# A Flamingo block on eight cores: 16-bit value products, feed-forward per batch, fused layer norms, a half-wise second quantisation and new orders

## The chip, the cores and the metric

One Trainium2 chip, all eight of its cores, each with 4 of the 32 batches and all the weights; the cores don't talk to each other. The metric is the device time of the slowest core in microseconds. The engines are called PE (TensorE), DVE (VectorE), ACT (ScalarE), POOL (GpSimd) and SP (SyncE, which issues the transfers).

## The reference

Per batch there are 128 tokens of 256 features, 16 heads of 16 features and a hidden width of 1024:

```
h  = LN(x)
a1 = LN1(h  + MHA(h, h, h; tgt_mask))         # self-attention      "A"
a2 = LN2(a1 + MHA(a1, ctx, ctx; src_mask))    # cross-attention     "B"
f  = LN3(a2 + relu(a2 @ w1 + b1) @ w2 + b2)   # feed-forward        "C"
x1 = x + tanh(g_xattn) * f
y  = LN(x1)                                   # BitNet feed-forward "E"
g, u = bitlinear(y, w_gate), bitlinear(y, w_up)
out = x1 + tanh(g_ffn) * bitlinear(silu(g) * u, w_down)
```

`bitlinear` rounds each token's row to 8 bits by the row's largest absolute value, and the weights to -1, 0 or 1 by the mean absolute weight. All else is computed in fp32.

## The kernel before

A core's 4 batches are two groups (g = 0, 1) of two batches (b or k = 0, 1), so a group has 256 tokens. The program is cut into named steps, and for each engine a hand-written table, `ORDER`, lists the steps in the order in which that engine takes them: `0:B.W.1` is the output projection (W) of cross-attention (B) for batch 1 of group 0. An engine never goes past a step that waits. Semaphores join the engines, and the tables also decide which of the three PSUM lanes a step gets (`BANK`).

An attention unit is one batch of A or B. Its steps are: `smax` (the row maxima of the scores, four heads at a time: products on PE, reduction on DVE), `M` (the negated maxima transposed), `scores` in two halves of eight heads (L802 products, L804 adds the maxima, L797 the mask) into the one 1024-wide PSUM tile `st`, an exponential per half on ACT (L970) from `st` into `e32` (four buffers), `values` per half (L817: one fp32 product per head; its 128x128 operand is the exponentials, its 17 columns are the head's values and a one that sums the row), a division on DVE, `O` (transposes), `W` (output projection, L670; the residual and the statistics on DVE, L1165 and L1100 to L1110) and `N` (the layer norm's end). A layer norm goes through four engines' steps: DVE statistics, POOL power and shift (`power`, L1327 and L1330), ACT normalisation (`normalize`, L940), and POOL gain and bias (L1345, L1352).

C and E work on a whole group: `C.T`, four `C.F` steps (w1, 256 columns at a time, L670), `C.F2` per batch (w2, bias L682), `C.stats`, `C.apply`; then `E.norm`, `E.amax`, `E.quant`, `E.TQ` (L716), eight `E.GU.k.j` (gate for even j, up for odd; products L864, tanh on ACT L1010, two multiplications on DVE L1230 and L1235), `E.Q2.k` (the row's largest value over 1024, L1239, four small DVE operations, then ACT's rounding, L1000) and `E.DN.k.j` (transposes L870, evacuation L1014, down projection L874, output L1252).

At the start DVE clears four large tiles (`stk`, L1044) before its first layer norm statistics; later it clips the three quantised weight matrices (`set.clip`, L1088 and L1089). In PE's table both `C.F2` steps of group 0, the feed-forward of group 1 and all of E come after `1:B.W.1`, the last step of attention:

```
0:C.T 1:B.values.1.1 0:C.F.1 0:C.F.0 0:C.F.3 1:B.O.1 0:C.F.2 1:B.W.1 0:C.F2.0 0:C.F2.1
```

## Time and profile before

| | us |
|---|---|
| runs of the kernel before, median of 3 (lowest to highest) | 217.4 (216.93 to 218.61) |
| the profiled execution's own time | 218.75 |
| its span, first to last instruction of the slowest core (core 6) | 216.8 |
| spans of the eight cores | 212.8 to 216.8 |
| busy in the span: PE / DVE / ACT / POOL | 170.9 / 109.1 / 75.1 / 36.8 |

The rows come from one execution, of its slowest core; 1.95 us of the execution's own time lie outside the span. L numbers are lines of the kernel before. PE records overlap because matmuls are pipelined: what one costs is read from the distance of two starts, not from its own length. An fp32 product often shows as two records.

### The profile page before, as it was taken

How to read it: one execution, taken by the hardware profiler on the slowest of the kernel's cores; microseconds unless marked ns; L12 is line 12 of the kernel's file. 1: busy time of each engine (PE TensorE's matmuls, PEld its weight loads, DVE VectorE, ACT ScalarE, POOL GpSimd, SP SyncE). 2: the span in 40 equal slices, each digit the busy share in tenths (PEclk: the TensorE clock that was granted, in tenths of full speed). 3: DMA queues.
4: the chain of work that ended last, by engine and by line, in shares of the span. 5: the costliest groups of instructions: out<-in, count | busy, mean ns of one | idle time of the engine just before them, and what ended most of it. 6: DMA issues, size and time to landing. Idle time of an engine off the chain costs nothing.

```text
span 216.8 us, 3075 instructions; the slowest of 8 cores (212.8 to 216.8 us)
## 1 busy us (share of the span) xinstructions
PE 170.9 (79%) x1152; PEld 136.0 (63%) x1154; DVE 109.1 (50%) x266; ACT 75.1 (35%) x109; POOL 36.8 (17%) x75
## 2 busy tenths in 40 slices
PE   0059899899999997669899999999577598246583
PEld 0048686699889794359788899878454266231162
DVE  6832448745462333844454684231363775633850
ACT  2142422362292820262250254211325232453442
POOL 7294000000053030400000153105320002010000
PEclk9999999999699985997557599999999999855858
DMA  6725979799800099128100000000000000000001
GB/s 120 246 91 155 140 114 120 188 242 268 144 4 2 3 162 205 20 51 190 51 3 0 2 3 2 0 0 3 0 0 0 0 3 0 24 0 24 0 0 48
DMA packets 8022, 14.25 MB, mean 66 GB/s; under 512 B 1456, under 2 KB 6214, under 8 KB 7369
## 3 DMA queue, kind: packets, MB, share of 16 engines
q1 hardware_dynamic: 7398, 13.92, 29.7%
q10 hardware_dynamic: 611, 0.15, 0.4%
q8 instruction: 9, 0.15, 0.3%
q14 instruction: 4, 0.03, 0.1%
HBM read 9.34 MB, written 0.54 MB: 46 GB/s over the span
## 4 chain that ended last, share of the span: by engine, by line
PE 65%; DVE 16%; ACT 9%; issue 5%; POOL 4%; POOLq 0%; DVEq 0%; ACTq 0%
PE av L817 15%; PE lin_C L670 10%; PE lin_A L670 7%; PE lin_B L670 6%; PE st L802 4%; PE st L804 4%; PE smax L774 3%; POOL lrs L1327 2%; DVE lst L1100 2%; ACT late L940 2%; PE st L797 2%; DVE stk_Q L1044 2%; DVE late L1230 2%; PE smax L767 1%; PE smax L770 1%
## 5 line engine op out<-in xcount | busy, mean ns | idle before, releaser
L817 PE MATMUL av<-v_all,e 128*128 128x17 f32 x256 | 34.6, 280 | 0.0
L817 PEld LDWEIGHTS av<-v_all,e 128*128 128x128 f32 x256 | 34.4, 216 | 0.3
L1327 POOL TENSOR_TENSOR lrs<-lve,neghalf 128x1 f32<-128x1 f32 (+1 forms) x14 | 8.7, 619 | 139.7 <-DVE lve L1110 139.7
L802 PE MATMUL st<-stk_Q,stk_K 128*128 128x128 f16 x128 | 19.3, 236 | 2.7 <-ACT e L970 2.7
L802 PEld LDWEIGHTS st<-stk_Q,stk_K 128*128 128x128 f16 x128 | 13.9, 109 | 3.6 <-ACT e L970 3.3
L1134 DVE TENSOR_REDUCE nm_B<-smax 128x4 f32<-128x512 f32 x16 | 10.7, 687 | 8.7 <-PE smax L774 8.5
L774 PEld LDWEIGHTS smax<-stk_K,stk_Q 128*128 128x128 f16 x128 | 11.5, 110 | 5.8 <-issue 2.8
L774 PE MATMUL smax<-stk_K,stk_Q 128*128 128x128 f16 x128 | 14.4, 243 | 0.0
L710 PE MATMUL lin_A<-ident,h 128*128 128x128 f32 x16 | 3.0, 315 | 14.1 <-ACT h L940 13.4
L970 ACT ACTIVATE e<-st,xcol 128x1024 f32<-128x1024 f32 x8 | 8.9, 1113 | 13.7 <-PE st L804 13.7
L1134 DVE TENSOR_REDUCE nm_A<-smax 128x4 f32<-128x512 f32 x16 | 10.6, 686 | 5.4 <-PE smax L774 5.1
L710 PEld LDWEIGHTS lin_A<-ident,h 128*128 128x128 f32 x16 | 2.1, 165 | 14.3 <-issue 14.2
L970 ACT ACTIVATE e<-st 128x1024 f32<-128x1024 f32 x8 | 8.2, 1020 | 7.6 <-PE st L804 7.6
L804 PE MATMUL st<-mT_B,head_row 128*128 128x128 bf16 x64 | 10.4, 254 | 0.0
L1153 DVE RECIPROCAL rsum<-av 128x16 f32<-128x16 f32 x8 | 2.1, 256 | 15.4 <-PE av L817 15.4
L804 PE MATMUL st<-mT_A,head_row 128*128 128x128 bf16 x64 | 8.9, 219 | 0.0
L770 PE MATMUL smax<-xrow,huge_row 128*128 128x512 bf16 x16 | 7.8, 488 | 1.1 <-DVE nm_B L1134 1.1
L670 PE MATMUL lin_A<-hT_C,w 128*128 128x256 f32 x32 | 8.0, 380 | 0.0
L670 PE MATMUL lin_C<-hT_C,w 128*128 128x256 f32 x32 | 8.0, 380 | 0.0
L804 PEld LDWEIGHTS st<-mT_B,head_row 128*128 128x128 bf16 x64 | 7.4, 116 | 0.2
L804 PEld LDWEIGHTS st<-mT_A,head_row 128*128 128x128 bf16 x64 | 6.3, 98 | 1.9
L767 PE MATMUL smax<-mask_add,ident_huge 128*128 128x512 bf16 x16 | 6.5, 409 | 1.0 <-DVE nm_A L1134 1.0
(235 smaller groups left out, 363.9 us busy)
## 6 DMA issues: line engine op xcount, KB each, us to landing
w<-in_ff_w SPq DMA_DIRECT2D x2, 1024.0 KB, 8.0
late<-in_pairs SPq DMA_DIRECT2D x2, 512.0 KB, 6.3
stk_Q<-qk_AQ SPq DMA_DIRECT2D x8, 128.0 KB, 4.1
stk_K<-qk_AK SPq DMA_DIRECT2D x8, 128.0 KB, 4.7
late<-in_w_gate SPq DMA_DIRECT2D x1, 1024.0 KB, 5.9
late<-in_w_up SPq DMA_DIRECT2D x1, 1024.0 KB, 8.6
late<-in_w_down SPq DMA_DIRECT2D x1, 1024.0 KB, 12.7
stk_K<-qk_BK SPq DMA_DIRECT2D x8, 128.0 KB, 7.3
```

The costliest lines, as they stand in the source:

```text
L670: mm = eng.matmul(dst, lhs(k), rhs(k), start=(start and k == 0), stop=(end and k == n_k - 1))
L710: mm = eng.transpose(bank[:, at:at + P], src[:, b, c * P:(c + 1) * P], ident[:, :])
L767: eng.matmul(bank[:, :], ident_huge[:, :], mb.unsqueeze(1).to_broadcast([P, 4, P]), start=True, stop=True)
L770: eng.matmul(bank[:, :], huge_row[:, :], xrow[:, G * g + b:G * g + b + 1, :].to_broadcast([P, 4, P]), start=True, stop=True)
L774: mm = eng.matmul(bank[:, i * P:(i + 1) * P], stk[g, "Q"][:, h, tok], stk[g, "K"][:, h, tok], start=False, stop=True, skip_group_check=True)
L797: eng.matmul(st[:, k2 * 512:(k2 + 1) * 512], ident_huge[:, :], mbT.unsqueeze(1).to_broadcast([P, 4, P]), start=True, stop=True)
L802: eng.matmul(dst, stk[st_.g, "K"][:, h, tok], stk[st_.g, "Q"][:, h, tok], start=(s == "B"), stop=False, skip_group_check=True)
L804: mm = eng.matmul(dst, head_row[:, h, :], mT[s][:, b, :], start=False, stop=True, skip_group_check=True)
L817: mm = eng.matmul(av[:, h * VA:h * VA + VA], e32[:, (n - 1) % NE, i * P:(i + 1) * P], v[s][st_.g][:, b, h, :], start=True, stop=True, skip ...
L970: eng.activation(e32[:, (n - 1) % NE, :], st[:, :], ACT.Exp, scale=SCORE, bias=mask).then_inc(st_drained, 1)
L1134: eng.tensor_reduce(nm[s][:, b, 4 * part:4 * part + 4], smax[(turn - 1) % 2][:, :].rearrange("p (h k) -> p h k", h=4), AX_X, ALU.max, nega ...
L1327: eng.tensor_tensor(lrs[n][:, a:b], lve[n][:, a:b], neghalf[:, 0:b - a], ALU.pow).then_inc(ln_rstd[n], 1)
```

## The change

1. **Values in 16 bits.** The exponentials and the values are each split into a high and a low fp16 part. A head's product becomes three (high by high, high by low, low by high), 24 instead of 8 instructions in a half's program. ACT takes the exponential twice, in fp32 and in fp16, and only the second frees `st`; POOL subtracts the one from the other (128x1024, a new step `scores` on POOL); `e32` has two buffers instead of four, so an exponential waits for the subtraction two halves back. V, which DVE alone evacuated, leaves PSUM in two parts, by ACT (high) and by DVE (low).
2. **Layer norms.** The shift on POOL, ACT's normalisation and POOL's gain and bias go. In their place come two DVE operations in `N`: (x - mean) * gain, which doesn't need the power, and (that) * rstd + bias. The first layer norm (`Ap.N`) is one DVE operation per batch. In `C.apply` the second operation adds x plus bias, which POOL has summed ahead (`C.base`).
3. **C and E per batch.** Every step from `C.T` to `E.TQ` is one batch's. `C.F` has two steps per batch of four 128-column tiles.
4. **Second quantisation in halves.** A step `R` takes the first half's largest value early; ACT rounds two halves of 512, and each lets its own transposes start. `tanhg` has two buffers.
5. **Orders.** The clearing of `stk` becomes four DVE steps, `set.zero`, behind the first layer norms. On PE the whole feed-forward of group 0, its first `E.TQ`, its first four `E.GU` and the first feed-forward step of group 1's batch 0 come before `1:B.W.1`. Banks and the order of the loads are new too.

```diff
-        1:B.O.1 0:C.F.2 1:B.W.1 0:C.F2.0 0:C.F2.1 1:C.T 1:C.F.0 1:C.F.3 1:C.F.1 1:C.F.2 0:E.TQ
...
+        1:B.values.1.1 0:E.GU.0.3 1:C.F.0.1 1:B.O.1 1:C.F.0.0 1:B.W.1 1:C.F2.0 0:E.TQ.1 0:E.DN.0.0
...
-        1:A.N.0 1:A.W.1 1:A.N.1 0:B.W.0 0:B.N.0 0:B.W.1 0:B.N.1 1:B.W.0 1:B.W.1 1:B.N.0 1:B.N.1
...
+        0:A.scores.1.0 0:A.scores.1.1 0:C.base 0:A.W.0 1:A.scores.0.0 0:A.W.1 1:A.scores.0.1
...
-        e32 = sb("e32", [P, NE, 1024], F32)
+        e32 = sb("e32", [P, 2, 1024], F32)
+        ehi = sb("ehi", [P, NE, 1024], F16)
+        elo = sb("elo", [P, NE, 1024], F16)
...
                         eng.wait_ge(u_brow, 16)
                         eng.wait_ge(u_raw[8], 16)
-                    for j in range(2):
-                        f = 2 * st_.step[2] + j
-                        dst = bank[:, j * T:(j + 1) * T]
-                        bias(dst, "ff_b1", f * P, P, T)
-                        mm = products(dst, lambda c: w1[:, c, f * P:(f + 1) * P], lambda c: hT["C"][:, c, :],
-                                      DC, start=False)
+                    for j in range(4):
+                        f = 4 * st_.step[3] + j
+                        dst = bank[:, j * P:(j + 1) * P]
+                        bias(dst, "ff_b1", f * P, P, P)
+                        mm = products(dst, lambda c: w1[:, c, f * P:(f + 1) * P],
+                                      lambda c: hT["C"][:, c, b * P:(b + 1) * P], DC, start=False)
...
-                eng.wait_ge(st_drained, n)
+                eng.wait_ge(elo_ready, n)
                 for i in range(8):
                     h = 8 * hf + i
-                    mm = eng.matmul(av[:, h * VA:h * VA + VA], e32[:, (n - 1) % NE, i * P:(i + 1) * P],
-                                    v[s][st_.g][:, b, h, :], start=True, stop=True, skip_group_check=True)
+                    dst = av[:, h * VA:h * VA + VA]
+                    high_e, low_e = ehi[:, (n - 1) % NE, i * P:(i + 1) * P], elo[:, (n - 1) % NE, i * P:(i + 1) * P]
+                    eng.matmul(dst, high_e, vhi[s][st_.g][:, b, h, :], start=True, stop=False, skip_group_check=True)
+                    eng.matmul(av[:, h * VA:h * VA + DH], high_e, vlo[s][st_.g][:, b, h, :], start=False, stop=False,
+                               skip_group_check=True)
+                    mm = eng.matmul(dst, low_e, vhi[s][st_.g][:, b, h, :], start=False, stop=True, skip_group_check=True)
                 mm.then_inc(av_filled, 1)
...
-                    eng.wait_ge(q2_ready, G * st_.g + k + 1)
+                    eng.wait_ge(q2_ready, 2 * (G * st_.g + k) + j + 1)
...
                 if what == "scores":
                     n = count("scores", g, st_.step)
                     eng.wait_ge(st_filled, n)
-                    wait(eng, av_filled, n - NE)
+                    wait(eng, elo_ready, n - 2)
                     if (s, g, b, hf) == ("B", 0, 0, 0):
                         eng.wait_ge(u_dve, 6)
                     mask = xcol[:, G * g + b:G * g + b + 1] if s == "B" else 0.0
-                    eng.activation(e32[:, (n - 1) % NE, :], st[:, :], ACT.Exp, scale=SCORE, bias=mask).then_inc(st_drained, 1)
+                    eng.activation(e32[:, (n - 1) % 2, :], st[:, :], ACT.Exp, scale=SCORE, bias=mask)
+                    wait(eng, av_filled, n - NE)
+                    eng.activation(ehi[:, (n - 1) % NE, :], st[:, :], ACT.Exp, scale=SCORE, bias=mask).then_inc(st_drained, 1)
...
                 elif name == "Q2":
 
                     eng.wait_ge(scale2, G * g + k + 1)
-                    wait(eng, *(st_.full(("E", "DN", k - 1, 1)) if k else st_.full(("E", "DN", G - 1, 1), back=1)))
-                    eng.activation(q2m[:, :], z2[:, :], ACT.Identity, scale=s2[:, 0:1], bias=magic_col[:, 0:1]).then_inc(q2_ready, 1)
+                    for h in range(2):
+                        wait(eng, *(st_.full(("E", "DN", k - 1, h)) if k else st_.full(("E", "DN", G - 1, h), back=1)))
+                        eng.activation(q2m[:, h * 512:(h + 1) * 512], z2[:, h * 512:(h + 1) * 512], ACT.Identity,
+                                       scale=s2[:, 0:1], bias=magic_col[:, 0:1]).then_inc(q2_ready, 1)
...
 
-            for g in range(NG):
-                for t in "QK":
-                    eng.memset(stk[g, t][QROWS:P, :, :].rearrange("p h n -> p (h n)").bitcast(F32), 0.0).then_inc(u_zero, 1)
...
+                elif what == "zero":
+                    eng.memset(stk[n // 2, "QK"[n % 2]][QROWS:P, :, :].rearrange("p h n -> p (h n)").bitcast(F32),
+                               0.0).then_inc(u_zero, 1)
...
+                elif what == "N":
+
+                    n, nxt = LN_OF[s], NEXT[s]
+                    if g == 0 and b == 0:
+                        eng.wait_ge(u_ln, 16)
+                    eng.scalar_tensor_tensor(nrm[s][:, b, :], res[s][:, b, :], lmv[n][:, b, 0:1], lng[n][:, :], ALU.subtract,
+                                             ALU.mult).then_inc(ln_gain[n], 1)
...
+                        wait(eng, *st_.read(("C", "F2", b), back=1))
+                    eng.scalar_tensor_tensor(hin[nxt][g % 2][:, b, :], nrm[s][:, b, :], lrs[n][:, b:b + 1], lnb[n][:, :],
...
                 if kind == "apply":
 
-                    eng.wait_ge(ln_out[3], g + 1)
...
+                    eng.scalar_tensor_tensor(nrm["C"][:, k, :], res["C"][:, k, :], lmv[3][:, k, 0:1], lng[3][:, :],
+                                             ALU.subtract, ALU.mult).then_inc(ln_gain[3], 1)
+                    eng.wait_ge(ln_gain[3], v)
+                    eng.wait_ge(ln_rstd[3], v)
+                    eng.wait_ge(base_ready, 2 * g + 2)
+                    eng.scalar_tensor_tensor(x1[g][:, k, :], nrm["C"][:, k, :], lrs[3][:, k:k + 1], x_a[g][:, k, :],
+                                             ALU.mult, ALU.add).then_inc(ln_out[3], 1)
 
...
                 if kind == "norm":
 
-                    eng.wait_ge(x1_ready, g + 1)
-                    stats(4, g + 1, range(G), lambda i: x1[g][:, i, :])
-                if kind == "amax":
-
-                    eng.wait_ge(ln_out[4], g + 1)
+                    eng.wait_ge(ln_out[3], v)
+                    stats(4, v, range(k, k + 1), lambda i: x1[g][:, i, :])
+                    wait(eng, *st_.full(("E", "TQ", k), back=1))
+                    eng.tensor_scalar(h4[:, k, :], x1[g][:, k, :], lmv[4][:, k, 0:1], None, ALU.subtract).then_inc(ln_diff, 1)
+                    eng.wait_ge(ln_diff, v)
+                    eng.tensor_reduce(mx[:, k:k + 1], h4[:, k, :], AX_X, ALU.max, apply_absolute_value=True).then_inc(amax1, 1)
+                if kind == "quant":
+
+                    eng.wait_ge(amax1, v)
+                    eng.wait_ge(ln_rstd[4], v)
+                    eng.tensor_scalar(am1[:, k:k + 1], mx[:, k:k + 1], lrs[4][:, k:k + 1], 1e-5, ALU.mult, ALU.max).then_inc(q_small, 1)
+                    eng.wait_ge(q_small, 4 * v - 3)
+                    eng.reciprocal(s1[:, k:k + 1], am1[:, k:k + 1]).then_inc(q_small, 1)
+                    eng.wait_ge(q_small, 4 * v - 2)
+                    eng.tensor_scalar(c1[:, k:k + 1], s1[:, k:k + 1], lrs[4][:, k:k + 1], QMAX, ALU.mult, ALU.mult).then_inc(ln_out[4], 1)
                     if g == 0:
...
+                if kind == "R":
+
+                    eng.wait_ge(*st_.read(("E", "GU", k, 1)))
+                    eng.tensor_reduce(am2[:, 0:1], z2[:, 0:512], AX_X, ALU.max, apply_absolute_value=True).then_inc(amax2, 1)
+                    eng.wait_ge(amax2, 2 * v - 1)
+                    eng.wait_ge(q_small, 4 * v)
+                    eng.tensor_scalar(ta[:, :], am2[:, 0:1], kap[:, k:k + 1], 1e-5, ALU.mult, ALU.max).then_inc(small2, 1)
                 if kind == "Q2":
 
                     eng.wait_ge(*st_.read(("E", "GU", k, 3)))
-                    eng.tensor_reduce(am2[:, :], z2[:, :], AX_X, ALU.max, apply_absolute_value=True).then_inc(amax2, 1)
-                    eng.wait_ge(amax2, G * g + k + 1)
-                    eng.tensor_scalar(t2[:, :], am2[:, :], kap[:, k:k + 1], 1e-5, ALU.mult, ALU.max).then_inc(small2, 1)
-                    eng.wait_ge(small2, 3 * (G * g + k) + 1)
+                    eng.tensor_reduce(am2[:, 1:2], z2[:, 512:1024], AX_X, ALU.max, apply_absolute_value=True).then_inc(amax2, 1)
+                    eng.wait_ge(amax2, 2 * v)
+                    eng.wait_ge(small2, 4 * v - 3)
...
+                elif st_.step == ("Ap", "N"):
+                    eng.wait_ge(ln_rstd[0], st_.g + 1)
+                    for b in range(G):
+                        i_ = eng.tensor_scalar(hin["A"][st_.g][:, b, :], x_a[st_.g][:, b, :], lmv[0][:, b, 0:1],
+                                               lrs[0][:, b:b + 1], ALU.subtract, ALU.mult)
+                    i_.then_inc(ln_out[0], 1)
...
                 wait(eng, ln_out[n], value - (G if len(slots) == 1 else 1))
                 a, b = slots[0], slots[-1] + 1
                 eng.tensor_tensor(lrs[n][:, a:b], lve[n][:, a:b], neghalf[:, 0:b - a], ALU.pow).then_inc(ln_rstd[n], 1)
-                eng.wait_ge(ln_rstd[n], value)
-                for k in slots:
-                    i_ = eng.tensor_scalar(lsh[n][:, k:k + 1], lmv[n][:, k, 0:1], lrs[n][:, k:k + 1], -1.0, ALU.mult, ALU.mult)
-                i_.then_inc(ln_shift[n], 1)
-
             def unit_step(st_, s, what, b, hf=0):
 
                 g = st_.g
                 n = LN_OF[s]
-                if what == "W":
+                if what == "scores":
+                    k = count("scores", g, st_.step)
+                    eng.wait_ge(st_drained, k)
+                    wait(eng, av_filled, k - NE)
+                    eng.tensor_tensor(elo[:, (k - 1) % NE, :], e32[:, (k - 1) % 2, :], ehi[:, (k - 1) % NE, :],
+                                      ALU.subtract).then_inc(elo_ready, 1)
+                elif what == "W":
...
-                elif what == "N":
-
-                    nxt = NEXT[s]
-                    eng.wait_ge(ln_out[n], G * g + b + 1)
-                    if g == 0 and b == 0:
-                        eng.wait_ge(u_ln, 16)
-                    eng.tensor_tensor(nrm[s][:, b, :], nrm[s][:, b, :], lng[n][:, :], ALU.mult).then_inc(ln_gain[n], 1)
-                    eng.wait_ge(ln_gain[n], G * g + b + 1)
-                    if s == "A":
-                        wait(eng, *st_.read(("B", "W", b), back=2))
-                    else:
...
+                elif name == "base":
+                    eng.wait_ge(ln_out[0], st_.g + 1)
+                    eng.wait_ge(u_gain, 2)
+                    for b in range(G):
+                        eng.tensor_tensor(x_a[st_.g][:, b, :], x_a[st_.g][:, b, :], lnb[3][:, :], ALU.add).then_inc(base_ready, 1)
```

On POOL, behind the copy of the bias rows, before. `lrs` is the power's result, `lsh` the shift, `res_A` a self-attention unit's residual (gain), `h` the next stage's input (bias):

```order
L1327 TENSOR_TENSOR lrs<-lve,neghalf 128x2
L1330 TENSOR_SCALAR lsh<-lmv,lrs 128x1 x2
L1327 TENSOR_TENSOR lrs<-lve,neghalf 128x1
L1330 TENSOR_SCALAR lsh<-lmv,lrs 128x1
L1345 TENSOR_TENSOR res_A<-res_A,ln_all 128x256
L1352 TENSOR_TENSOR h<-res_A,ln_all 128x256
```

The same place on POOL in the changed kernel, where `elo` is the low part of the exponentials and `x` the block's input:

```order
L1377 TENSOR_TENSOR lrs<-lve,neghalf 128x2
L1386 TENSOR_TENSOR elo<-e,ehi 128x1024 x4
L1406 TENSOR_TENSOR x<-x,ln_all 128x256 x2
L1377 TENSOR_TENSOR lrs<-lve,neghalf 128x1
L1386 TENSOR_TENSOR elo<-e,ehi 128x1024
L1377 TENSOR_TENSOR lrs<-lve,neghalf 128x1
L1386 TENSOR_TENSOR elo<-e,ehi 128x1024 x2
```

Four subtractions of 128x1024 now stand between the first layer norm's power and that of the first attention unit, and one or two before each further power; the shifts, gains and biases are gone.

On PE, from the last output projection of attention (`w_BVO`), before. `brows` and `level` add a bias; `w` beside `late` is w2, `ident` transposes:

```order
L682 MATMUL lin_A<-brows,level 128x256
L670 MATMUL lin_A<-w_BVO,oT_B 128x256 x2
L682 MATMUL lin_B<-brows,level 128x256
L670 MATMUL lin_B<-w,late 128x256 x8
L682 MATMUL lin_C<-brows,level 128x256
L670 MATMUL lin_C<-w,late 128x256 x8
L710 MATMUL lin_B<-ident,h 128x128 x4
```

The same place on PE in the changed kernel; `wgT` and `wuT` are the gate and up weights, `q1T` the quantised rows:

```order
L699 MATMUL lin_C<-brows,level 128x256
L687 MATMUL lin_C<-w_BVO,oT_B 128x256 x2
L699 MATMUL lin_A<-brows,level 128x256
L687 MATMUL lin_A<-w,late 128x256 x8
L734 MATMUL lin_B<-ident,late 128x128 x2
L893 MATMUL lin_C<-ident,late 128x128 x4
L893 MATMUL lin_A<-ident,late 128x128 x4
L887 MATMUL lin_B<-wgT,q1T 128x512 x2
L722 MATMUL lin_A<-ident,h 128x128 x2
L887 MATMUL lin_C<-wuT,q1T 128x512 x2
L887 MATMUL lin_A<-wgT,q1T 128x512 x2
```

What follows the last projection is now one `F2` of group 1 (batch 0) and group 0's quantised feed-forward; both `F2` of group 0 stand ahead of it.

## Rows read from the trace of the kernel before

**Rows 1.** Head of the profile page.

```profile
span 216.8 us, 3075 instructions; the slowest of 8 cores (212.8 to 216.8 us)
```

**Rows 2.** Three stretches of the span: busy time of each engine (x instructions), granted PE clock.

```profile
0.00:13.40 13.40, 0.00 (x0) 0.01 (x1) 10.38 (x20) 3.21 (x5) 7.63 (x22) 1.00 0.57 149
13.40:145.20 131.80, 123.70 (x938) 104.67 (x938) 62.96 (x155) 47.16 (x66) 20.68 (x36) 0.88 0.43 89
145.20:216.80 71.60, 47.23 (x215) 31.30 (x216) 35.72 (x91) 24.69 (x38) 8.46 (x18) 0.85 0.02 8
```

**Rows 3.** The costliest groups on PE and ScalarE: busy us, mean ns | idle before, releaser.

```profile
L817 PE MATMUL av<-v_all,e 128*128 128x17 f32 x256 | 34.6, 280 | 0.0
...
L802 PE MATMUL st<-stk_Q,stk_K 128*128 128x128 f16 x128 | 19.3, 236 | 2.7 <-ACT e L970 2.7
...
L970 ACT ACTIVATE e<-st,xcol 128x1024 f32<-128x1024 f32 x8 | 8.9, 1113 | 13.7 <-PE st L804 13.7
...
L670 PE MATMUL lin_C<-w,late 128*128 128x256 f32 x32 | 7.2, 379 | 0.0
```

**Rows 4.** PE timeline from 43.9 us (self-attention): start us, duration us, line, operation.

```profile
43.90 0.22 PE L802 MATMUL st<-stk_Q,stk_K 128*128 128x128 f16 x1
...
44.35 1.91 PE L817 MATMUL av<-v_all,e 128*128 128x17 f32 x16
46.11 0.38 PE L767 MATMUL smax<-mask_add,ident_huge 128*128 128x512 bf16 x1
```

**Rows 5.** Groups on GpSimd by form: busy us, mean ns of one.

```profile
L1308 POOL CAST head_row<-head_pair 128x1024 bf16<-128x1024 f32 x2 | 2.1, 1057 | 0.1
...
L1345 POOL TENSOR_TENSOR res_A<-res_A,ln_all 128x256 f32<-128x256 f32 x4 | 2.9, 725 | 2.9 <-ACT res_A L940 2.9
...
L1285 POOL CAST identb<-ident 128x128 bf16<-128x128 f32 x1 | 0.3, 291 | 0.1
```

**Rows 6.** Timelines of VectorE (89 to 128 us) and GpSimd (127 us), one after the other.

```profile
89.65 0.63 DVE L1142 CAST nm_B<-nm_B 128x16 bf16<-128x16 f32 x1
...
97.28 0.17 DVE L1142 CAST nm_B<-nm_B 128x16 bf16<-128x16 f32 x1
...
126.37 1.79 DVE L1089 TENSOR_SCALAR wdT<-late 128x2048 bf16<-128x2048 f32 x1
...
127.16 1.59 POOL L1352 TENSOR_TENSOR h<-res_B,ln_all 128x256 f32<-128x256 f32 x1
```

**Rows 7.** Chain that ended last, 85.7 to 90.5 us: start us, duration us.

```profile
85.72 0.44 DVE res_A L1165
...
87.10 0.56 POOL lrs L1327
...
89.53 0.73 POOL h L1352
...
90.40 0.64 PE lin_A L710 x4
```

**Rows 8.** The same chain in the first 14 us, then GpSimd at 15.8 us.

```profile
7.64 1.76 DVE stk_K L1044
...
13.42 0.66 PE lin_A L710 x2
...
15.82 1.90 POOL L1318 COPY brows_qk<-brows 128x1024 f16<-128x1024 f16 x1
```

**Rows 9.** Groups on VectorE by form: busy us, mean ns of one.

```profile
L1230 DVE SCALAR_TENSOR_TENSOR late<-late,lin_C 128x512 f32<-128x512 f32 x4 | 2.8, 688 | 6.5 <-ACT late L1010 6.4
...
L1165 DVE TENSOR_TENSOR res_A<-lin_B,h 128x256 f32<-128x256 f32 x2 | 0.8, 425 | 0.8 <-PE lin_B L670 0.8
```

**Rows 10.** The chain that ended last, from 201 us to the end.

```profile
203.24 1.25 ACT late L1000
...
211.45 0.87 PE lin_B L870 x4
...
214.16 0.48 DVE late L1252
```

382 lines of the change are left out of this document (194 added, 188 removed).

## The prediction

> **What bounds the kernel now.** I read the head of the page first: a span of 216.8 us on the slowest core [rows 1]. Then the busy time by stretch [rows 2]. The reader is to see three regimes. Until 13.4 us PE has nothing. From 13.4 to 145.2 us PE is busy 123.7 of 131.8 us, while DVE has 63.0, ACT 47.2 and POOL 20.7: attention is bound by PE. From 145.2 us, when the last output projection is issued, PE is busy 47.2 of 71.6 and DVE 35.7: nothing is full, so the end is a chain that hops between engines. Third, the costliest groups [rows 3] and a stretch of PE's timeline [rows 4]: the fp32 value products are the dearest on PE, and PE waits for the exponential only 2.7 us in all. Last, the chain of waits in attention, at the start and at the end [rows 7, 8, 10].
>
> So the change is summed in two parts: when the last output projection ends (145.2 before), and what is left behind it (71.6 before).
>
> **Part one, up to the last output projection.**
>
> *Values.* Eight fp32 products of a half show as 16 records; the next step starts at 46.11, so they take 46.11 - 44.35 = 1.76 us, 0.11 a record [rows 4]. The eight 16-bit instructions between 43.90 and 44.35 take 0.45, 0.056 each [rows 4]. The operand that must be loaded is 128x128 in both, so I price the 24 new ones at 24 x 0.056 = 1.34. Sixteen halves save 16 x 0.42 = 6.7 us.
>
> *Feed-forward moved ahead.* Two `F2` at 7.2/2 = 3.6 [rows 3]; the feed-forward step of group 1's batch 0: eight tiles, each a bias of 0.056 and two fp32 products of two records at 0.11, 3.9; eight 512-column products at 4 x 0.056 = 0.22, 1.8; two sets of transposes, 0.4. Together 13.3 us more PE work before that point. It leaves part two.
>
> *Exponential and subtraction.* A half's chain before was scores, one exponential of 1.1 [rows 3], values. Now it is scores, two exponentials, a subtraction, values; `st` is held for 1.1 us longer. POOL has no such subtraction before. Lower bound: a cast of 128x1024 with one source, 1.06. Upper: four times the two-source 128x256, 4 x 0.725 = 2.9 [rows 5]. With a fixed part (0.29 for 128 columns against 1.06 for 1024 leaves 0.18) it is 0.18 + 4 x 0.545 = 2.36; I take that, since its nearest row is the two-source one. The added latency is 1.1 + 2.36 = 3.5 per half, 16 x 3.5 = 55 if all of it showed, nothing if the table always has other work. POOL has 16 x 2.36 = 38 us more, and loses the gains, the biases and the shifts, in about 130 us: it isn't full. PE's table puts between a half's scores and its values mostly one to four other steps, but several of those wait for `st` themselves. I take 5 us net, a little under a tenth of the upper end; the ends stay in the range.
>
> *DVE beside POOL.* A cast on DVE took 0.63 beside a POOL operation of 0.72, and 0.17 alone; a clip took 1.79 while POOL's bias stretched from 0.73 [rows 7] to 1.59 [rows 6]. So certain operations of the two exclude each other. There are 16 long POOL operations now, and DVE's new fused operations and casts may queue behind them: 16 x 2.36 = 38 us at worst, half of that if DVE meets them midway. Most DVE work in attention doesn't set PE's pace (63 of 132 us) and I take 4 us, with ends 0 and 19.
>
> The Trainium skill (SBUF — State Buffer, section Who interferes with whom) gives the same exclusion: a DVE operation in its two-port mode, or with two SBUF sources, and a GpSimd one that reads SBUF block each other for their whole length. By it the first fused operation of `N` and the two-source operations of E would be affected as well as the casts; it speaks against the change, and the trace agrees in the cast's 0.63 against 0.17.
>
> *Layer norms.* From the residual at 85.72 to PE's next transpose at 90.40 is 4.7 us [rows 7]. New: up to the end of the power (87.10 + 0.56 = 87.66) the same, then one fused operation at DVE's 0.43 [rows 9] and a start: 2.5. Mostly PE has other work meanwhile (8 us of idle in the stretch [rows 2]); I take -3, ends 0 and -8.
>
> *Start.* DVE clears until 7.64 + 1.76 = 9.4 and the first transposes start at 13.42 [rows 8]. Clearing later could bring them several us forward. But the first Q product's bias waits for POOL's copy of the bias rows, 15.82 + 1.90 = 17.7 [rows 8], behind the constants that POOL makes anyway. I take 0, at best -2.7.
>
> Sum: 145.2 - 6.7 + 13.3 + 5 + 4 - 3 + 0 = 157.8.
>
> **Part two, behind it.** Before: 71.6. DVE now has 80 instructions behind the last residual, more than any other engine's share: 19 on 512 columns at 0.69 and 17 on 256 at 0.43 [rows 9], 5 evacuations or reductions taken at 0.43 as well, 35 small ones at 0.19 (0.17 for the cast alone [rows 6]), 13.1 + 7.3 + 2.1 + 6.6 = 29 us. Waits that it can't fill: the first layer norm after the projection (2.5); the last batch's `F2` (3.6 less what DVE has beside it, 1.4); 0.5 at a tanh; the last chain, half of the rounding (1.25/2 = 0.6) and, as before, from the last transposes to the output (214.16 + 0.48 - 211.45 = 3.2, of which 0.5 is counted), 3.3; the output transfer, 216.8 - 214.64 = 2.2 [rows 1, 10]. Together 9.9. With 1 us for the granted clock, which is 0.85 there [rows 2], it is 40. Lower end: the chain of the last batch alone, nothing queued before it, about 33 to 35. Upper end: if the per-batch steps of one batch hardly hide the other's, 71.6 - 13.3 (moved away) = 58.
>
> Span 157.8 + 40 = 197.8, and 1.95 outside it: 199.7. That stands against the profiled execution's 218.75; the runs' median is 217.4, 0.9938 of it: 198.5, say **198 us**.
>
> **Rivals.**
>
> 1. *Slower: the subtraction is exposed.* Mechanism: `values` can't start before POOL is done, POOL is in order, DVE blocks it by turns, `st` is held for two exponentials, and PE's table hasn't enough between. Per half it costs 2.36 + 1.1 less what is hidden. My sum leaves 217.4 - 198 = 19.4 us; over 16 halves it decides from 1.2 us more per half than taken. If the subtraction's whole 2.36 shows, 16 x 2.36 = 38 less the 5 taken: 198 + 33 = 231 us. For: the chain per half grows from 1.1 to 4.6, and a half's work on PE is now 1.34 plus scores and maxima. Against: four halves of two units are in flight, and PE waits for the exponential only 2.7 us now [rows 3]. Chance 0.07.
> 2. *DVE becomes the bound before the last projection.* The work of group 0's feed-forward that moves ahead needs DVE as well (seven operations on 512 columns at 0.69, some ten on 256 at 0.43, some thirty small ones at 0.19: 15 us), the layer norms' ends go there (16 fused operations x 0.43 = 7), and waits at POOL come on top: 63 + 15 + 7 = 85 us, and with the 19 to 38 of waits above it nears the 130 that there are, in cross-attention first. Then PE waits and the moved work isn't hidden. Price: 8 to 10 us, 206 to 208. Chance 0.17.
> 3. *The 16-bit operands load faster than 0.056.* If an instruction of 17 columns takes half of that, 0.027, a half takes 0.65 and 16 halves save another 11: 187 us. For: what such an instruction has to load is half of what an fp32 one has, the columns are few, and no row shows what a 16-bit load takes without 128 columns behind it. Against: no row shows a short 16-bit product faster. Chance 0.15.
> 4. *The change does not shorten the end:* what moved ahead only swaps places, and part two stays at its upper end of 58. That is 157.8 + 58 + 1.95 = 217.8, times 0.9938 = 216.4 us, within 1% of before. For: PE loses only 13.3 us there and the chain is made of the same steps. Against: DVE's queue there sums to 29. Chance 0.03.
>
> The forecast has 0.58.
>
> **How the numbers follow.** A difference of 1% is about what a measurement of this kernel can tell from none. Faster by over 1%: forecast, rivals two and three, 0.58 + 0.17 + 0.15 = 0.90. Within 1%: rival four, 0.03. Slower: rival one, 0.07. The range reaches down to 185 (rival three and a part two at its lower end of 35) and up to 212 (rival two and 4 us of exclusion over what is taken); outside stand rival one and the extremes of the others.
>
> **What would show it.** In the changed kernel's profile: PE's 24 instructions of a values half from the first start to the next step's (1.34; near 0.65 is rival three); POOL's subtraction near 2.4 each; the last output projection's end near 158, and 40 us behind it; DVE casts and fused operations longer than 0.17 and 0.43 beside a subtraction; PE's idle time ended by POOL (`elo`) and by ACT, 5 us in all by my sum, over 25 by rival one. I am wrong if PE waits in every half for `elo`, if DVE is over 85% busy from 90 us to the last projection, or if the stretch behind it stays over 50 us.

## The result and the profile after

The changed kernel takes 192.9 us (median of 4 runs, 191.1 to 193.2) against 217.5 before: a ratio of 0.885, with a 95% interval of 0.878 to 0.891. The forecast was 198, the range 185 to 212. The profiled execution took 192.83 us. In some executions the cores of one die show a lower granted clock and take longer; the times below are medians of the others, of which the kernel before with 16-bit values but no low part has only one.

The head of the page and the three stretches, cut at the issue of the last output projection's successor. The columns of the stretches are those of [rows 2]:

```profile
span 191.0 us, 3581 instructions; the slowest of 8 cores (185.4 to 191.0 us)
```

```profile
0.00:12.00 12.00, 0.91 (x4) 0.72 (x4) 3.48 (x11) 1.49 (x2) 7.99 (x21) 1.00 0.72 197
12.00:150.40 138.40, 116.17 (x1189) 93.45 (x1189) 94.76 (x225) 63.14 (x85) 48.83 (x38) 0.94 0.37 82
150.40:191.00 40.60, 31.08 (x171) 21.50 (x169) 28.95 (x89) 18.47 (x30) 2.82 (x5) 0.87 0.04 14
```

In [rows 2] the last projection was over at 145.2 and 71.6 us were left. Now it is over at 150.4 and 40.6 us are left. In the middle stretch PE is busy 116.2 of 138.4 us where it was busy 123.7 of 131.8: its work got shorter and its waits grew from 8.1 to 22.2 us. The granted clock there is 0.94 against 0.88.

PE's timeline around the last two values halves, answering to [rows 4]:

```profile
143.12 0.17 PE L838 MATMUL av<-vhi_all,ehi 128*128 128x17 f16 x1
...
144.31 0.17 PE L841 MATMUL av<-vhi_all,elo 128*128 128x17 f16 x1
144.34 0.59 PE L887 MATMUL lin_A<-wuT,q1T 128*128 128x512 bf16 x2
...
150.41 0.27 PE L699 MATMUL lin_A<-brows,level 128*128 128x256 f16 x1
```

Two halves, 48 products, stand between 143.12 and 144.34: 1.22 us, 0.61 a half and 0.0255 a product, against 1.76 a half before. What the feed-forward costs per batch is in three rows of the same view, one tile of 128 columns with its bias:

```profile
130.95 0.22 PE L697 MATMUL lin_B<-level,brows 128*128 128x128 f16 x1
131.00 0.66 PE L687 MATMUL lin_B<-hT_C,w 128*128 128x128 f32 x4
131.50 0.22 PE L697 MATMUL lin_B<-level,brows 128*128 128x128 f16 x1
```

A tile takes 0.55 us, eight of them 4.4.

The costliest groups that are new, and what PE waited for (engine, line, releaser: us in total, times, longest):

```profile
L1386 POOL TENSOR_TENSOR elo<-e,ehi 128x1024 f16<-128x1024 f32 x16 | 35.0, 2185 | 55.5 <-ACT ehi L992 55.5
...
L816 PE MATMUL st<-mask_add,ident_huge 128*128 128x512 bf16 x16 | 6.6, 411 | 3.2 <-ACT ehi L992 2.8
```

```profile
PE lin_C L729 <- DVE h L1309: 11.1, 1, 11.1
PE lin_B L676 <- ACT res_A L945: 3.4, 1, 3.4
PE st L816 <- ACT ehi L992: 2.8, 3, 1.2
PE lin_B L803 <- DVE nm_B L1162: 2.6, 1, 2.6
PE lin_B L803 <- DVE nm_A L1162: 2.5, 2, 1.4
...
PE lin_B L729 <- DVE h L1199: 0.7, 2, 0.5
...
PE av L838 <- POOL elo L1386: 0.6, 2, 0.4
```

The subtraction takes 2.13 us almost each time (mean 2.19), and PE waits 0.6 us for it in the whole program and 2.8 us for the second exponential. The largest waits after the start are elsewhere: the maxima on their way to `M` (5.1 us) and the bias preparation at the start (3.4).

VectorE beside the subtractions, GpSimd's rows first:

```profile
126.31 2.12 POOL L1386 TENSOR_TENSOR elo<-e,ehi 128x1024 f16<-128x1024 f32 x1
...
136.97 2.13 POOL L1386 TENSOR_TENSOR elo<-e,ehi 128x1024 f16<-128x1024 f32 x1
```

```profile
125.46 0.48 DVE L1191 SCALAR_TENSOR_TENSOR res_B<-res_B,lmv,ln_all 128x256 f32<-128x256 f32 x1
126.44 2.27 DVE L1199 SCALAR_TENSOR_TENSOR h<-res_B,lrs,ln_all 128x256 f32<-128x256 f32 x1 [0.51 <-POOL lrs L1377]
...
137.18 2.20 DVE L1191 SCALAR_TENSOR_TENSOR res_B<-res_B,lmv,ln_all 128x256 f32<-128x256 f32 x1
```

A fused operation of 0.48 us takes 2.27 and 2.20 when it meets a subtraction. The reader is to see that this is rare: of the sixteen fused operations of the attention units two are stretched like this and one to 0.78.

### The profile page after: what moved, and what is told of

It is laid out like the page before. It is cut to its first block, busy times and chain, and to the rows that moved or that the text cites. A ratio compares the mean times of both kernels' runs of the same rounds, so it can differ in the third digit from the quotient of the medians.

```text
span 191.0 us, 3581 instructions; the slowest of 8 cores (185.4 to 191.0 us)
## 1 busy us (share of the span) xinstructions
PE 148.2 (78%) x1362; PEld 115.7 (61%) x1362; DVE 127.2 (67%) x322; ACT 83.1 (43%) x117; POOL 59.6 (31%) x63
## 4 chain that ended last, share of the span: by engine, by line
PE 43%; DVE 16%; issue 15%; POOL 10%; ACT 8%; DMA 6%; SPq 1%; POOLq 0%; DVEq 0%; ACTq 0%
PE lin_C L687 10%; POOL elo L1386 7%; PE lin_B L687 7%; PE lin_A L687 4%; DMA late<-in_pairs 3%; DMA stk_K<-qk_AK 3%; ACT ehi L992 2%; PE lin_C L897 2%; PE lin_B L676 2%; POOL lrs L1377 2%; DVE nm_A L1152 2%; ACT e L990 2%; PE smax L793 2%; DVE h L1199 1%; PE st L823 1%
## 5 line engine op out<-in xcount | busy, mean ns | idle before, releaser
L1386 POOL TENSOR_TENSOR elo<-e,ehi 128x1024 f16<-128x1024 f32 x16 | 35.0, 2185 | 55.5 <-ACT ehi L992 55.5
L1377 POOL TENSOR_TENSOR lrs<-lve,neghalf 128x1 f32<-128x1 f32 (+1 forms) x18 | 10.9, 606 | 54.3 <-DVE lve L1122 54.3
L990 ACT ACTIVATE e<-st,xcol 128x1024 f32<-128x1024 f32 x8 | 8.9, 1116 | 15.8 <-PE st L823 15.8
L838 PE MATMUL av<-vhi_all,ehi 128*128 128x17 f16 x128 | 11.0, 171 | 0.7 <-POOL elo L1386 0.6
L838 PEld LDWEIGHTS av<-vhi_all,ehi 128*128 128x128 f16 x128 | 10.2, 96 | 1.6 <-POOL elo L1386 1.1
L841 PE MATMUL av<-vhi_all,elo 128*128 128x17 f16 x128 | 11.0, 171 | 0.0
L729 PE MATMUL lin_C<-ident,h 128*128 128x128 f32 x8 | 1.7, 350 | 11.1 <-DVE h L1309 11.1
L841 PEld LDWEIGHTS av<-vhi_all,elo 128*128 128x128 f16 x128 | 10.0, 96 | 0.0
L687 PE MATMUL lin_B<-hT_C,w 128*128 128x128 f32 x64 | 9.3, 288 | 0.0
L816 PE MATMUL st<-mask_add,ident_huge 128*128 128x512 bf16 x16 | 6.6, 411 | 3.2 <-ACT ehi L992 2.8
L992 ACT ACTIVATE ehi<-st,xcol 128x1024 f16<-128x1024 f32 x8 | 8.9, 1108 | 0.0
L687 PEld LDWEIGHTS lin_B<-hT_C,w 128*128 128x128 f32 x64 | 8.4, 192 | 0.3
```

What stands on the lines that cost most here:

```text
L687: mm = eng.matmul(dst, lhs(k), rhs(k), start=(start and k == 0), stop=(end and k == n_k - 1))
L816: eng.matmul(st[:, k2 * 512:(k2 + 1) * 512], ident_huge[:, :], mbT.unsqueeze(1).to_broadcast([P, 4, P]), start=True, stop=True)
L838: eng.matmul(dst, high_e, vhi[s][st_.g][:, b, h, :], start=True, stop=False, skip_group_check=True)
L841: mm = eng.matmul(dst, low_e, vhi[s][st_.g][:, b, h, :], start=False, stop=True, skip_group_check=True)
L990: eng.activation(e32[:, (n - 1) % 2, :], st[:, :], ACT.Exp, scale=SCORE, bias=mask)
L992: eng.activation(ehi[:, (n - 1) % NE, :], st[:, :], ACT.Exp, scale=SCORE, bias=mask).then_inc(st_drained, 1)
```

## The experiments

Three theories run through them. A: PE sets the pace up to the last projection, and the longer way from scores to values lies beside other work. B: that way is exposed. C, formed after the first four runs: it is exposed unless PE's table has other work to put there, and the feed-forward moved ahead is that work.

### The parts of the value change

**Values in fp32 again**, all else as changed:

```diff
-                eng.wait_ge(elo_ready, n)
+                eng.wait_ge(st_drained, n)
...
+                    mm = eng.matmul(dst, e32[:, (n - 1) % NE, i * P:(i + 1) * P], vhi[s][st_.g][:, b, h, :], start=True, stop=True,
```

> The changed kernel with the fp32 value products back: one fp32 product per head, one exponential per half into four fp32 buffers, no subtraction on POOL; orders, layer norms, per-batch steps and halves stay. Theory A (PE sets the pace up to the last output projection, and a half's 24 products cost 0.61 us against 1.76): 16 x 1.15 = 18.4 us come back, less 3 to 7 us of waits for the second exponential and of DVE beside POOL that go away, so 204 to 209 us. Rival B (the added exponential and subtraction, or DVE, set the pace there, so the short products buy little): 190 to 198 us.

Measured 211.9 us (0.966 of before, 0.960 to 0.973), 19 us more than the changed kernel by the medians, 17.7 by the ratios (before ran at 218.4 beside it). A's direction, 3 us beyond its upper end. By the stretches further down, PE is busy 138.5 us up to the last projection where the changed kernel has 116.2, 22.3 more, and its idle time is 18.1 against 22.2, so 4.1 us of waits did go away, as A expected; the products cost more than A's 18.4. The two kernels' traces show why. In the changed kernel the 16 halves take 10.2 us of PE. In the kernel before they take 32.6: 1.76 each at full clock, and up to 3.37 below it, as in the half from 100.95 to 104.32, where the granted clock is 0.50 (the 1.2 GHz level; it fell between 99 and 100, after a wait of 1.9 us that ended at 97.67). So an fp32 half follows the granted clock, and 16-bit values are worth 22.4 us of PE on these cores and not 18.4.

**No low part of the exponentials.** The subtraction step is empty, the first exponential and the third product go:

```diff
-                    eng.activation(e32[:, (n - 1) % 2, :], st[:, :], ACT.Exp, scale=SCORE, bias=mask)
-                    wait(eng, av_filled, n - NE)
...
-                    mm = eng.matmul(dst, low_e, vhi[s][st_.g][:, b, h, :], start=False, stop=True, skip_group_check=True)
```

> The changed kernel without the low part of the exponentials: one fp16 exponential per half, no subtraction, two products per head in place of three (the term low exponential by high value is left out of the computation). Theory A: 8 x 16 x 0.0255 = 3.3 us of PE, the 3.4 us that PE waits for the second exponential or the subtraction, and some of the 4 us that DVE loses beside POOL: 183 to 189 us. Rival B (exponential and subtraction exposed in each half): 16 x 3.2 = over 20 us less, under 173 us. DVE's fused operations, 2.2 us at worst in the changed kernel, should all be near 0.48 if the subtraction was what held them.

Measured 190.8 us (0.874, 0.870 to 0.877): only 2 us less, outside A's range on the small side and far from B's. In the final order the low part costs about 2 us. The fused operations at the same places:

```profile
124.97 0.48 DVE L1188 SCALAR_TENSOR_TENSOR res_B<-res_B,lmv,ln_all 128x256 f32<-128x256 f32 x1
125.96 0.48 DVE L1196 SCALAR_TENSOR_TENSOR h<-res_B,lrs,ln_all 128x256 f32<-128x256 f32 x1 [0.51 <-POOL lrs L1374]
...
136.27 0.47 DVE L1188 SCALAR_TENSOR_TENSOR res_B<-res_B,lmv,ln_all 128x256 f32<-128x256 f32 x1
```

They are 0.48 and 0.47, so it was the subtraction that stretched them. What the stretching alone costs was not isolated; with the subtraction, the exponential and the product it is 2 us together.

**Every subtraction twice.**

```diff
+                                      ALU.subtract).then_inc(elo_first, 1)
+                    eng.wait_ge(elo_first, k)
+                    eng.tensor_tensor(elo[:, (k - 1) % NE, :], e32[:, (k - 1) % 2, :], ehi[:, (k - 1) % NE, :],
                                       ALU.subtract).then_inc(elo_ready, 1)
```

> The changed kernel with every subtraction on POOL done twice, one behind the other, the same result: 16 x 2.15 = 34 us more on POOL and on the way from scores to values. Theory A (the table of PE has other work between a half's scores and its values): 2 to 12 us more, 195 to 205 us. Rival B (the subtraction is on the path): 25 to 34 us more, 218 to 227 us.

Measured 217.1 us (0.995, 0.989 to 1.001): 24 us more by the ratios and by the medians, 1 us below B's range. The profiled execution took 219.2 us. PE's wait for the subtraction in it, and the middle stretch:

```profile
PE av L838 <- POOL elo L1389: 15.4, 8, 2.9
```

```profile
12.00:178.40 166.40, 127.85 (x1191) 102.24 (x1192) 116.12 (x226) 63.50 (x86) 82.09 (x54) 0.87 0.32 68
```

One subtraction is hidden; with a second one PE waits in 8 of the 16 halves. The cost comes in two parts: PE's idle time in the stretch is 38.6 us against 22.2, and its busy time 127.9 against 116.2, at a granted clock of 0.87 against 0.94. The instructions are the same. Each core cut at its own last projection, the eight cores have 35 to 39 us of idle time against 21 to 24, and 121 to 127 us of busy time against 110 to 116.

**The kernel before with 16-bit values alone**, old orders:

```diff
-                eng.wait_ge(st_drained, n)
+                eng.wait_ge(elo_ready, n)
...
+                    eng.activation(e32[:, (n - 1) % 2, :], st[:, :], ACT.Exp, scale=SCORE, bias=mask)
...
+        0:A.scores.1.0 0:A.scores.1.1 0:A.W.0 1:A.scores.0.0 0:A.N.0 0:A.W.1 1:A.scores.0.1 0:A.N.1
```

> The kernel before with the 16-bit values alone: three products per head, two exponentials, the subtraction put into POOL's table, both parts of V made by DVE; the old orders, layer norms and group-wise feed-forward. Theory A: 18.4 us less on PE, 5 to 9 us of it lost to the longer way from scores to values under an order that was not made for it: 203 to 210 us. Rival B (that way is exposed): no gain or slower, 215 to 235 us.

Measured 223.9 us (1.026, 1.022 to 1.029): slower than the 218.4 beside it by 5.5. Theory A fell here. PE's waits and the stretches:

```profile
PE av L833 <- POOL elo L1361: 15.7, 12, 3.1
...
PE st L816 <- ACT ehi L990: 6.7, 4, 2.9
...
PE st L811 <- ACT ehi L990: 1.8, 3, 0.9
```

```profile
12.00:150.20 138.20, 106.13 (x1068) 83.22 (x1069) 75.77 (x166) 63.02 (x84) 56.28 (x56) 0.87 0.38 85
150.20:222.10 71.90, 47.06 (x216) 31.85 (x214) 35.63 (x91) 24.59 (x38) 8.46 (x18) 0.83 0.02 8
```

PE is busy 106.1 us in the middle stretch, 17.6 less than in [rows 2]: the products did get shorter. But it waits for the subtraction in 12 of 16 halves, 15.7 us, and 8.5 us for the second exponential (2.7 us for the one exponential in [rows 3]), and the stretch ends 5 us later than before. What is behind it has not changed.

**The same without the low part.** The edit is that of the second experiment, on the kernel before:

> The kernel before with 16-bit values alone as in the earlier run, but without the low part of the exponentials: one fp16 exponential per half, no subtraction, two products per head (low exponential by high value is left out of the computation). Theory C (in the old order it was the second exponential and the subtraction that ate the shorter products): PE's waits for the subtraction and for the freed scores tile go, the 18.4 + 3.3 us of shorter products show, 196 to 204 us. Rival D (the old order has other limits, the shorter products open waits anyway): over 208 us.

198.7 us in a single execution, as theory C said: 25 us less than with the low part. By the pace of 0.0255 us a product, the third product is 3.3 us of that (an estimate). So in the old order it is the second exponential and the subtraction, some 20 us of them, that eat the shorter products and more.

### The feed-forward ahead of the last projection

**All of the feed-forward behind attention**, on every engine, by the tables alone. This puts back more than the change moved: the kernel before had group 0's transposes and first layer (`0:C.T` and the four `0:C.F`) ahead of the last projection, and this run has them behind it.

```diff
-        1:B.values.1.1 0:E.GU.0.3 1:C.F.0.1 1:B.O.1 1:C.F.0.0 1:B.W.1 1:C.F2.0 0:E.TQ.1 0:E.DN.0.0
...
+        1:B.scores.1.0 1:B.O.0 1:B.W.0 1:B.scores.1.1 1:B.values.1.0 1:B.values.1.1 1:B.O.1 1:B.W.1
+        0:C.T.0 0:C.F.0.1 0:C.F.0.0 0:C.F2.0 0:C.T.1 0:C.F.1.0 0:C.F.1.1 0:E.TQ.0 0:E.GU.0.0 0:C.F2.1
```

> The changed kernel with its tables rewritten so that all of the feed-forward and the quantised feed-forward stand behind the last output projection of attention on every engine (with VectorE's two last layer norms of cross-attention, which need group 0's feed-forward first); nothing else moves. Theory A (moving the work ahead is what shortens the end): the last projection 10 to 15 us earlier than the changed kernel's 150.4, 58 to 66 us behind it, 198 to 208 us. Rival B (per-batch steps and halves shorten the end by themselves): 45 us or less behind it, 180 to 191 us.

Measured 216.4 us (0.996, 0.992 to 1.000). Theory A's direction, 8 us beyond its range: the whole gain is gone. The last projection comes 8.3 us earlier, where A said 10 to 15, and 71.1 us are left behind it, where A said 58 to 66. PE's wait for the subtraction, 0.6 us in the changed kernel, is 8.4 us here, all of it between 100 us and the last projection, where the moved work stands in the changed kernel:

```profile
PE av L838 <- POOL elo L1386: 8.4, 4, 3.6
```

**And with fp32 values as well**, the fourth corner:

> The changed kernel with both the fp32 values back and the feed-forward behind attention, the fourth corner of a square: both 192.9, feed-forward ahead without 16-bit values 211.9, 16-bit values without feed-forward ahead 216.5. Theory C (the feed-forward moved ahead fills the holes that the longer way from scores to values opens, and with fp32 products there are few holes to fill): less than the sum of the two effects, 214 to 224 us. Rival D (the two parts add up): 211.9 + 216.5 - 192.9 = 235 us.

Measured 224.5 us: C, 0.5 beyond its upper end, and not the 235 of a sum. The stretches up to the last projection and behind it, first 16-bit and behind, then fp32 and ahead, then fp32 and behind:

```profile
12.00:142.10 130.10, 96.59 (x1020) 75.84 (x1020) 80.57 (x178) 58.23 (x75) 45.72 (x34) 0.88 0.40 87
142.10:213.20 71.10, 56.37 (x341) 42.37 (x339) 43.69 (x133) 23.64 (x40) 5.27 (x9) 0.93 0.02 8
```

```profile
12.00:168.60 156.60, 138.47 (x1063) 116.93 (x1064) 89.54 (x225) 48.09 (x70) 13.71 (x22) 0.92 0.32 72
168.60:207.80 39.20, 28.86 (x169) 19.62 (x167) 28.60 (x87) 18.11 (x30) 2.83 (x5) 0.96 0.04 15
```

```profile
12.00:151.90 139.90, 120.38 (x891) 99.78 (x892) 74.14 (x172) 41.82 (x57) 10.56 (x16) 0.85 0.37 80
151.90:222.80 70.90, 56.05 (x340) 42.06 (x339) 43.70 (x133) 23.64 (x40) 5.27 (x9) 0.93 0.02 8
```

| us (up to the last projection: busy + idle PE; behind it) | feed-forward behind | ahead |
|---|---|---|
| fp32 values | 224.5 (120.4 + 19.5; 70.9) | 211.9 (138.5 + 18.1; 39.2) |
| 16-bit values | 216.4 (96.6 + 33.5; 71.1) | 192.9 (116.2 + 22.2; 40.6) |

The reader is to see three things. Moving the work ahead takes 31 us off the end in either row. In front it costs 18.1 us of PE time in the upper row and the idle time falls by 1.4; in the lower row it costs 19.6 us and the idle time falls by 11.3, of which 7.8 are the wait for the subtraction. And 16-bit values alone open 14 us of waits that the moved work then mostly fills. So 16-bit values are worth 8 us without the moved work and 19 with it, and the moved work 13 us with fp32 values and 24 with 16-bit ones. The moved work of this square is all of group 0's feed-forward and what the change moved besides, about 9 us of PE more than the change moved (16 tiles of group 0 at 0.55, an estimate).

### The small parts

**The second quantisation whole again:**

```diff
+                    eng.tensor_reduce(am2[:, 0:1], z2[:, 0:1024], AX_X, ALU.max, apply_absolute_value=True).then_inc(amax2, 1)
...
+                    eng.activation(q2m[:, :], z2[:, :], ACT.Identity, scale=s2[:, 0:1], bias=magic_col[:, 0:1]).then_inc(q2_ready, 2)
```

> The changed kernel with the second quantisation whole again: no early maximum of the first half (the step is empty), one maximum over 1024, one rounding of 1024 that releases both sets of transposes. Theory A (the last batch's chain sets the end): 1.23 - 0.69 on VectorE and 0.62 on ScalarE come back once, 1.0 to 2.0 us slower, 194 to 195.5 us. Rival B (hidden behind other batches): within 0.5 us.

Measured 192.5 us (0.888, 0.885 to 0.891): no difference, theory B. The last part of the chain that ended last, of the changed kernel and of this one:

```profile
182.98 1.87 PE lin_C L897 x8
184.84 0.85 PE lin_A L893 x4
```

```profile
183.50 1.25 ACT late L1014
...
184.89 0.64 PE lin_A L893 x4
```

The last transposes start at 184.84 with the halves and at 184.89 without. With them the other batch's down products run at 182.98 and the last batch's transposes queue behind them; without them the rounding of 1.25 us ends just in time for the same start. The early release is given back in PE's queue; PE's granted clock in the last 11 us is 0.66 with the halves and 0.81 without, on the one core of either run that is shown; what that adds was not isolated.

**Clearing the tiles at the head again**, by the order alone:

```diff
-        0:set.w.1 0:Ap.norm 0:Ap.N 0:set.rows 1:Ap.norm 0:set.w.4 0:set.w.5 0:set.w.0 0:set.bv.0 0:Ap.Q
...
+        0:set.zero.0 0:set.zero.1 0:set.zero.2 0:set.zero.3 0:set.w.1 0:Ap.norm 0:Ap.N 0:set.rows
```

> The changed kernel with the four clearings of the stk tiles back at the head of VectorE's table. The first layer norm's statistics then start at about 9.4 us where they start at 7.9. Theory A (the first attention products wait for the copy of the bias rows until 18.3 us, not for the layer norm): within 0.7 us. Rival B (the start is on the path): 1.5 to 3 us slower, 194.5 to 196 us.

Measured 194.6 us (0.898, 0.893 to 0.903): 1.7 us slower by the medians and 3.0 by the ratios, in B's range. PE's first transposes come 6.3 us later (a wait of 17.4 us against 11.1) and the last projection 3.3 us later.

**The first layer norm at the head of VectorE's table:**

```diff
-        0:set.w.1 0:Ap.norm 0:Ap.N 0:set.rows 1:Ap.norm 0:set.w.4 0:set.w.5 0:set.w.0 0:set.bv.0 0:Ap.Q
+        0:Ap.norm 0:Ap.N 0:set.w.1 0:set.rows 1:Ap.norm 0:set.w.4 0:set.w.5 0:set.w.0 0:set.bv.0 0:Ap.Q
```

> The changed kernel with the first layer norm's two VectorE steps ahead of the copy of a head re-layout that waits for a load until 7.4 us. Theory A (the bias rows' copy gates the first products): PE's first transposes come some us earlier, but the time stays within 0.7 us. Rival B: 2 to 4 us faster, 189 to 191 us.

Measured 192.1 us (0.886, 0.882 to 0.890): A. PE starts 2.4 us earlier and then waits 4.7 us for the bias preparation where it waited 3.4.

**The layer norms of attention as before** (normalisation on ACT, shift, gain and bias on POOL):

```diff
+                    eng.tensor_tensor(nrm[s][:, b, :], nrm[s][:, b, :], lng[n][:, :], ALU.mult).then_inc(ln_gain[n], 1)
+                    eng.wait_ge(ln_gain[n], G * g + b + 1)
...
+                    eng.tensor_tensor(hin[nxt][g % 2][:, b, :], nrm[s][:, b, :], lnb[n][:, :], ALU.add).then_inc(ln_out[n], 1)
```

> The changed kernel with the eight layer norms of attention as they were: shift on POOL, normalisation on ACT, gain and bias on POOL (steps put into ACT's and POOL's tables between those that they wait for and those that wait for them). Theory A (POOL takes the subtraction and the norms in order, so 8 x 1.7 = 14 us more there and chains 2 us longer): 3 to 9 us slower, 196 to 202 us. Rival B (the chains are hidden): within 1 us of the changed kernel.

Measured 222.6 us, 30 us slower: in A's direction at more than three times its upper end. PE's waits for the norms, and the middle stretch:

```profile
PE lin_B L731 <- POOL h L1414: 11.7, 2, 7.0
...
PE lin_A L724 <- POOL h L1414: 3.1, 1, 3.1
```

```profile
12.00:177.10 165.10, 126.28 (x1192) 101.67 (x1192) 88.50 (x213) 67.41 (x93) 62.63 (x59) 0.86 0.31 69
```

PE waits 14.8 us for POOL's bias where the changed kernel waits 0.7 for the fused operation. Idle time in the stretch is 38.8 us (22.2), busy time 126.3 (116.2) at a granted clock of 0.86 (0.94). POOL takes its steps in order, so each norm stands behind a subtraction and each subtraction behind a norm that waits for ACT. The steps had to be put into ACT's and POOL's tables by hand, and other places were not tried, so 30 us is what this placing costs and an upper bound on what the fusing is worth.

**No low part and the norm first:**

> The changed kernel without the low part of the exponentials (left out of the computation) and with the first layer norm at the head of VectorE's table, the two edits that were not slower. Theory A: what they gave alone, 2.1 and 0.7 us, adds up: 189 to 191 us. Rival B: each only moves the same wait, 190.5 to 192.5 us.

Measured 188.8 us, 0.2 below A's range: the gains add up or a little more, to 4 us by the medians. It is faster than both kernels, but leaves the low part of the exponentials out.

## Why the prediction was right, and where its steps missed

The sign and the range were right, and so was the length of the end. Two terms of part one were mis-sized, in opposite directions: the values saved three times what was forecast, and PE's waits grew by more than twice the forecast.

- *Values.* Forecast 6.7 us saved; at full clock it is 16 x 1.15 = 18.4, and on the slowest cores of the two profiled executions 32.6 - 10.2 = 22.4, as fp32 halves also ran at the lower clock. Rival three's price (0.65 a half) was the right one, 0.61 measured. The forecast took the pace of products that stream 128 columns as the price of products that stream 17. The Trainium skill (TensorE: Matmul & The Clock Gate, section Weight-path perf modes — Fast Weight Load (FWL) and DoubleRow) speaks for rival three: fast loading is on for 128 weights of any type but fp32; its factor of four is a theoretical one for fp8, and about two is what it has as measured. The trace agrees in direction, with 0.0255 us a product against 0.11 a record in fp32; no run separates the load from the streaming.
- *Feed-forward moved ahead.* Forecast 13.3. By the rows at full clock it is 13.3 plus 0.5 for the moved batch's step (4.4 against 3.9) plus 1.0 for group 0, whose tiles are narrower: 14.8. PE's busy time in the middle without the values halves rose by as much, from 91.1 to 106.0 us.
- *Exponential and subtraction.* Forecast 5 us net; PE waits 3.4 us for them in the changed kernel, and leaving out the low part altogether gives 2. The size was right for the wrong reason, which is luck: the forecast counted on the steps that PE's table has between a half's scores and its values and on halves in flight. The runs showed that the cover is the new order with the moved feed-forward in it: without it PE waits 8.4 us for the subtraction. In the old order the same step costs some 20 us, and doing the subtraction twice costs 24. Rival one's mechanism is real, and it decides under both of those.
- *DVE beside POOL.* Forecast 4 us on PE's way; the stretched operations lost 1.8 + 1.7 + 0.3 us on DVE, and what PE lost by that was not isolated. The exclusion of which the Trainium skill tells (SBUF — State Buffer, section Who interferes with whom) shows in the rows above, 2.27 against 0.48. Rival two's sign is absent: from 90 us to the last projection DVE is busy 44.5 of 60.4 us, 74% and not over 85%.
- *Layer norms.* Forecast 3 us saved; PE's waits for them fell from 2.1 to 0.7. But undoing them costs up to 30, because POOL takes them in order, between the subtractions. The forecast had costed the fusing on the old load of POOL.
- *Start.* Forecast 0, at best 2.7; PE's first transposes start 2.3 us earlier (11.09 against 13.42), but the first Q products only 0.3 us earlier (17.45 against 17.71), after a wait of 3.4 us for the bias preparation. Clearing at the head costs 1.7.
- *Waits, not in the sum.* PE's idle time in the middle grew by 14.1 us where the forecast's three terms (5 + 4 - 3) give 6. The largest waits there, for the maxima on their way to `M` (5.1 us) and for the bias preparation (3.4), have no term in the forecast, and PE had neither in that stretch before.

Sum for part one with the measured terms: 145.2 - 22.4 + 14.8 + 14.1 - 1.4 (the stretch's start) = 150.3, and 150.4 was measured where 157.8 was forecast. The 15.7 us of saving that the forecast lacked stand against 8.1 us of waits and 1.5 us of work that it lacked, so that 198 lies within 3% of the measured time is in part luck.

Part two: forecast 40, measured 40.6, with 28.95 us of DVE work where 29 were counted. How much of the 31 us that the end lost comes from the moved work, and how much from the steps per batch, the halves and the fused norms, no run separates. With all of the feed-forward behind the last projection the end is 71.1 us, 0.5 less than before, but it then holds more than the end of the kernel before: PE is busy 56.4 us in it against 47.2, and DVE 43.7 against 35.7. So with the new steps the place of the feed-forward decides the length of the end, 71.1 or 40.6 us; at the old length the new steps carry 9 us more of PE's work; and rival four, that the end stays long although the work moves, did not come about.

What stays open: why the kernel with fp32 values and the feed-forward behind attention is 7 us slower than the kernel before, although it has less to do ahead of the last projection. Its idle time in the middle is 19.5 us against 8.1, and 18.1 with the feed-forward ahead, so the place of the feed-forward did not open these waits. The largest are again those for the maxima on their way to `M` (5.7 us) and for the bias preparation (3.4). The new orders of attention are the likely cause; the old ones were not tried with the new steps.

## What to carry to other kernels

A cheaper step with a longer way to it is a trade: the busy time that PE wins turns into waits unless the table has other work for that place, so change the order and the step together, and measure the four corners before saying what a part is worth. Price an instruction by a row with the same moving width, or say that none exists and give the rival its weight. Slack is a length: one subtraction of 2.1 us per half was nearly free, a second one cost 24 us.

## What the runs showed of the hardware that was not expected

16-bit products of 17 columns hardly follow the granted clock. In the changed kernel at 78 to 81 us, at a granted clock of 0.50 (the 1.2 GHz level) from 78.0 on, after PE had been busy only 0.55 us between 74 and 76:

```profile
78.41 0.17 PE L839 MATMUL av<-vlo_A,ehi 128*128 128x16 f16 x1
...
78.97 0.17 PE L839 MATMUL av<-vlo_A,ehi 128*128 128x16 f16 x1
...
80.75 0.31 PE L821 MATMUL st<-stk_Q,stk_K 128*128 128x128 f16 x1
80.86 0.31 PE L823 MATMUL st<-mT_A,head_row 128*128 128x128 bf16 x1
```

Between 78.41 and 78.97 lie 21 products, 0.027 us each, against 0.0255 at full clock (2.4 GHz); the 128-column products behind them take 0.11 each, twice their 0.056 at full clock. An fp32 half of 17 columns, 1.76 us at full clock, took 3.37 at the lower one. By the Trainium skill (TensorE: Matmul & The Clock Gate, section Back-to-back issue gap) products of 1 to 64 columns at full clock come at an issue floor of about 25 ns; the trace agrees at full clock with 25.5, and shows 27 at the lower one.

More waiting can go with a lower granted clock. With the subtraction twice and with unfused norms, runs that have the changed kernel's PE instructions, the granted clock of the middle stretch is 0.87 and 0.86 against 0.94, and PE's busy time is 10 to 12 us longer, beside 16 to 17 us more of idle time. Idle time alone does not tell it: the kernel before has 0.88 with 8.1 us of idle time, and the one with fp32 values and the feed-forward behind has 0.85 with 19.5, where the changed kernel has 0.94 with 22.2. What sets the clock was not isolated.
